# A four-layer graph network on one core: softmax weights left in PSUM, layer 1's table made and stored in four parts, two padding tiles skipped

## The chip, the cores and the metric

The program runs on one core of one Trainium2 chip. The metric is the device time of the whole program in microseconds, the median of several runs. The kernel before takes 4559.54 us (three runs, 4555.45 to 4560.89). All data are fp32.

## What is computed

6250 nodes carry rows of 128 numbers, and 100000 edges, sorted by their target `dst`, join them. Each of four layers first normalizes the rows, then clips them at zero, and adds to x what the layer makes of them:

```python
h = relu(layernorm(x))
# layer 0: attention with 4 heads of 32, softmax over the edges of each target node
scores = sum(q[src] * k[dst]) * 32 ** -0.5;  ex = exp(scores - max over dst)
x += sum_heads((segment_sum(v[src] * ex / den[dst], dst)) @ Wscale.T) + h
# layer 1: degree-normalized sum (norm = deg_inv[src] * deg_inv[dst]), product with the own row, W1, bias, leaky relu
m = norm * (h[src] + h[src] * h[dst] @ W1.T + b1);  x += leaky(segment_sum(m, dst))
# layers 2 and 3: eight relations; one row of h @ W[rel] for each edge, summed by dst
x += relu(segment_sum(gate * weight1 * (h @ W2[rel])[src], dst))
x += h + segment_sum((h @ W3[rel])[src], dst)
```

## The kernel before

Nodes lie in 49 tiles of 128 rows (`X`, in SBUF throughout), edges in 784 tiles of 128, of which 782 hold real edges and two hold padding. PE is TensorE, DVE is VectorE, ACT is ScalarE, POOL is GpSimd and SP is SyncE. Every layer makes a table in DRAM, and then goes over all edge tiles: POOL gathers the 128 source rows of a tile with one indirect DMA, PE multiplies them with a one-hot matrix of the targets, which sums the rows by target, and DVE adds the product to the window of `SUMS` to which the tile belongs.

**Layer 0** (attention) uses 832 tiles in 208 packs of four; eight packs are a block. The table `qv_d` has 256 numbers a row, q and v. POOL's gathers (L935) go into a ring of 15 packs; a gather waits for the landing of the pack four before and for `weighed` of the pack 15 before. DVE works in slots, one pack in each: `times` (L593, gathered q times the key rows that PE spread into PSUM), `spread` (L585), `total` (L601, the sum over each head), and, ten packs behind, `weigh` (L672: the v rows times `ex`, both in SBUF, into `vw`) and four `add_step` (L665). Once a block come the scans for the running maximum (L607 to L644). ACT makes the one-hot matrices (`hots`, L1041 and L1045), copies `ex` from PSUM into SBUF once a block (`weights`, L1067) and copies it into the 33rd column of each head of `vw` for each pack (`columns`, L1052), from which the softmax's denominator is summed. PE spreads the keys (L1248) and makes the sums (L1290, four PSUM banks in turn).

**From layer 0 to layer 1's table.** In 13 batches of four tiles POOL divides the sums (`p0_in`, L947), PE transposes them (L1323), ACT copies them back (`turned_copy`, L1101), PE multiplies with Wscale (L1330), and DVE adds to `X` (L757), takes statistics (L765) and makes four one-hot matrices for layers' extra tiles (L541 into `big`). After the last batch DVE ends the statistics of all 49 tiles (L516 to L521), ACT takes the root, DVE the scale and shift (L526, L527) and 1/sqrt(degree) (`dinv`, L779). Then ACT makes `H` of the first 26 tiles (L1107) and DVE that of the other 23 (L786, L791); DVE copies `dinv` into the table's last column (L788) and multiplies `H` by `dinv` in four parts of 13, 13, 13 and 10 tiles (L795); SP stores each (L1490), and loads the weights of layers 2 and 3 (L1492, L1493) and a list (L1499) behind them. POOL clears `SUMS` (`zero`, L942) once `dinv` is there. The first gather of layer 1 (L923) waits for all four stores.

**Passes of layers 1 to 3** (`sum_pass`, `gather`, `pass_rows`). For each of the 784 tiles DVE builds a one-hot matrix (L541) and adds (L715), PE multiplies (L1349), ACT copies one tile into `keep_g` (L1032) and writes the index column of the tile eight ahead (L1016). Everything has eight slots, so the gather of a tile waits for the product and the copy of the tile eight before. Fourteen tiles a pass (numbers 52 and 108 of each 112) are not gathered by POOL: SP fetches them with 128 DMAs of one row each (`help_gather`, L1511). That leaves 770 gathers. 48 more tiles follow in `extra_products` (L1314), with one-hot matrices `onehot_x`.

```python
            for slot in range(PACKS + LAG + 2):
                g, d = slot, slot - LAG
                adds = [lambda j=j: add_step(d - 1, j) for j in range(PACK)] if 0 <= d - 1 < PACKS else [lambda: None] * PACK
                if g < PACKS:
                    times(g)
                adds[0]()
```

## Time and profile before

| | us |
|---|---|
| median of three runs | 4559.54 |
| profiled execution, its own time | 4555.16 |
| span of the profiled execution | 4553.1 |
| PE, DVE, ACT, POOL busy | 2868.8, 2409.9, 1652.2, 3133.8 |

The span is the stretch from the first to the last instruction of one execution under the profiler; its own time is 2.06 us longer, and 4.4 us under the median. Busy time of POOL counts the making of a gather's DMA descriptors, not the transfer. A row of the page names line, engine and operation, what it writes and reads, how often it ran, its busy time and mean duration, and the idle time of the engine ahead of it with what ended that. Lines are those of the kernel before.

### The profile page before, as it was taken

How to read it: one execution, taken by the hardware profiler on the slowest of the kernel's cores; microseconds unless marked ns; L12 is line 12 of the kernel's file. 1: busy time of each engine (PE TensorE's matmuls, PEld its weight loads, DVE VectorE, ACT ScalarE, POOL GpSimd, SP SyncE). 2: the span in 40 equal slices, each digit the busy share in tenths (PEclk: the TensorE clock that was granted, in tenths of full speed). 3: DMA queues.
4: the chain of work that ended last, by engine and by line, in shares of the span. 5: the costliest groups of instructions: out<-in, count | busy, mean ns of one | idle time of the engine just before them, and what ended most of it. 6: DMA issues, size and time to landing. Idle time of an engine off the chain costs nothing.

```text
span 4553.1 us, 97683 instructions
## 1 busy us (share of the span) xinstructions
PE 2868.8 (63%) x9778; PEld 2034.1 (45%) x9778; DVE 2409.9 (53%) x7855; ACT 1652.2 (36%) x6665; POOL 3133.8 (69%) x3310
## 2 busy tenths in 40 slices
PE   5566666666636666666667666666667666666665
PEld 4455555555524444444444444444444344444444
DVE  6577777777654444444465444444446444444444
ACT  3244444444423333333355333333333333333332
POOL 3777777777447777777742777777772677777775
PEclk9667776777655555555588555555558655555555
DMA  4544444444232222222214222222224322222222
GB/s 139 135 130 129 129 130 130 130 128 129 61 60 55 56 55 55 55 55 55 55 71 177 55 55 55 55 55 55 55 54 156 114 55 55 55 55 55 55 55 68
DMA packets 210001, 373.35 MB, mean 82 GB/s; under 512 B 68219, under 2 KB 130429, under 8 KB 209454
## 3 DMA queue, kind: packets, MB, share of 16 engines
q0 software_dynamic: 114432, 262.84, 22.9%
q1 hardware_dynamic: 95022, 105.57, 7.8%
q14 instruction: 491, 4.02, 0.3%
q8 instruction: 56, 0.92, 0.1%
HBM read 301.27 MB, written 66.89 MB: 81 GB/s over the span
## 4 chain that ended last, share of the span: by engine, by line
PE 29%; DMA 28%; issue 21%; POOL 11%; DVE 7%; DVEq 2%; ACT 1%; POOLq 1%; SPq 1%; ACTq 0%
DMA span<-t_d,idx 24%; PE ps L1349 20%; POOL span L935 8%; PE ps L1375 2%; DMA span<-qv_d,idx 2%; POOL rows L935 2%; PE ps L1376 2%; DVE onehot L541 1%; PE ps L1290 1%; PE ps L1248 1%; DVE SUMS L665 1%; PE ps L1314 1%; DVEq L434 1%; POOL span L923 1%; DVE work L672 1%
## 5 line engine op out<-in xcount | busy, mean ns | idle before, releaser
L923 POOL DMA_INDIRECT span<-t_d,idx x2310 | 2182.5, 945 | 858.6 <-PE ps L1349 453.5
L1349 PE MATMUL ps<-span,onehot 128*128 128x128 f32 (+1 forms) x4704 | 1798.5, 489 | 1157.4 <-issue 644.9
L1349 PEld LDWEIGHTS ps<-span,onehot 128*128 128x128 f32 x4704 | 1173.6, 311 | 1783.3 <-issue 1073.1
L1032 ACT ACTIVATE rows<-span 128x128 f32 (+1 forms) x2352 | 729.9, 310 | 1984.8 <-DMA span<-t_d,idx 1937.7
L715 DVE TENSOR_TENSOR SUMS<-SUMS,ps 128x128 f32 (+1 forms) x2352 | 680.4, 289 | 1325.0 <-PE ps L1349 1312.5
L541 DVE TENSOR_SCALAR onehot<-iota_row,col 128x128 f32<-128x128 f32 x2352 | 752.0, 320 | 335.8 <-PE ps L1349 318.0
L935 POOL DMA_INDIRECT span<-qv_d,idx x672 | 665.1, 990 | 209.5 <-issue 194.7
L1248 PE MATMUL ps<-big,work 128*128 x1664 | 341.1, 368 | 270.6 <-DVE work L585 268.9
L1248 PEld LDWEIGHTS ps<-big,work 128*128 128x128 f32 x1664 | 292.0, 264 | 319.7 <-issue 319.7
L1016 ACT ACTIVATE idx<-col 128x1 int32 (+1 forms) x2310 | 429.1, 187 | 3.0 <-issue 0.8
L1041 ACT ACTIVATE onehot<-iota_row,near 128x128 f32<-128x128 f32 x832 | 284.9, 392 | 307.1 <-PE ps L1290 299.8
L1290 PE MATMUL ps<-work,onehot 128*128 128x133 f32 x1664 | 343.9, 370 | 34.0 <-DVE work L672 33.4
L1290 PEld LDWEIGHTS ps<-work,onehot 128*128 128x128 f32 x1664 | 308.1, 271 | 55.5 <-DVE work L672 54.9
L665 DVE TENSOR_TENSOR SUMS<-SUMS,ps 128x133 f32 x832 | 237.9, 286 | 58.7 <-PE ps L1290 36.3
L593 DVE TENSOR_TENSOR work<-span,ps 128x512 f32<-128x512 f32 x168 | 115.2, 686 | 196.2 <-DMA span<-qv_d,idx 166.2
L935 POOL DMA_INDIRECT rows<-qv_d,idx x160 | 156.6, 979 | 48.7 <-issue 46.0
L1045 ACT ACTIVATE onehot<-onehot,ones 128x512 f32<-128x512 f32 x208 | 150.1, 722 | 6.7
L601 DVE TENSOR_REDUCE score<-work 128x16 f32<-128x512 f32 x208 | 141.2, 679 | 0.1
L903 POOL TENSOR_TENSOR X<-X,work 128x128 f32 (+1 forms) x98 | 44.3, 454 | 114.9 <-ACT work L995 114.9
L672 DVE TENSOR_TENSOR work<-span,ex 128x512 f32<-128x512 f32 x168 | 115.2, 685 | 0.0
L585 DVE TENSOR_SCALAR work<-work,iota_col 128x512 f32<-128x512 bf16 x208 | 107.5, 517 | 0.3 <-issue 0.3
L1375 PE MATMUL ps<-work 128*128 128x512 f32 x196 | 106.5, 626 | 0.0
(200 smaller groups left out, 1691.2 us busy)
## 6 DMA issues: line engine op xcount, KB each, us to landing
span<-t_d SPq DMA_DIRECT2D x3584, 0.5 KB
t_d<-rows SPq DMA_DIRECT2D x98, 512.0 KB, 2.6
span<-t_d,idx POOLq DMA_INDIRECT x2310
span<-t_d SPq DMA_DIRECT2D x1792, 0.5 KB
work<-near_d SPq DMA_DIRECT2D x208, 128.0 KB, 3.2
span<-qv_d,idx POOLq DMA_INDIRECT x672, 2.9
qv_d<-rows SPq DMA_DIRECT2D x49, 128.0 KB, 1.7
rows<-qv_d,idx POOLq DMA_INDIRECT x160, 2.8
```

The source lines that it names most:

```text
L541: return v.tensor_scalar(where, iota_row[:], col[:, 0, bass.ds(step, 1)], col[:, 3, bass.ds(step, 1)] if weighted else None, ALU.is_equal, ...
L665: v.tensor_tensor(to, to, ps[2 + j][:, 0:ACCW].rearrange("p (a f) -> p a f", a=1), ALU.add).then_inc(att["added"], 1)
L715: v.tensor_tensor(SUMS[:, at, 0:width], SUMS[:, at, 0:width], ps[k % RING][:, 0:width].rearrange("p (a f) -> p a f", a=1), ALU.add).then_i ...
L923: g.indirect_dma_start(ring[:, k % RING, 0:width], None, table, bass.IndirectOffsetOnAxis(ap=idx[:, k % RING:k % RING + 1], axis=0)).then_ ...
L935: g.indirect_dma_start(held(b)[:, s % PACK, :], None, qv_d[:, :], bass.IndirectOffsetOnAxis(ap=idx0[:, s:s + 1], axis=0)).then_inc(att["ro ...
L1016: a.activation(idx[:, k % RING:k % RING + 1], col[:, kind, bass.ds(s, 1)], ACT.Copy).then_inc(q["idx"], 1)
L1032: a.activation(where[:, bass.ds(at, 1), 0:width], rows_in.rearrange("p (a f) -> p a f", a=1), ACT.Copy).then_inc(done, 1)
L1041: a.activation(onehot[:, s % RING, :], iota_row[:], ACT.Abs, scale=-1.0, bias=near[:, s:s + 1]).then_inc(att["distance"], 1)
L1248: t.matmul(ps[g % 2][:, j * F:(j + 1) * F], hotT[:, g % 2, j, :], K[:, bass.ds(at_step[g * PACK + j], 1), :].rearrange("p a f -> p (a f)") ...
L1290: t.matmul(ps[2 + j][:, 0:ACCW], onehot[:, s % RING, :], vw[:, g % 2, j, :], start=True, stop=True).then_inc(att["summed"], 1)
L1349: t.matmul(ps[k % RING][:, 0:width], onehot[:, k % RING, :], rows_in, start=True, stop=True).then_inc(g["summed"], 1)
L1375: t.matmul(ps[b][:], hT[:, k, :], w[:, 0:half, :].rearrange("p q f -> p (q f)"), start=True, stop=True)
```

## The change

**Softmax weights stay in PSUM.** `ex` is no longer a tile in SBUF: PE's transpose (`turn_back`) writes it into one of two PSUM banks, and DVE's `weigh` reads it there. ACT's `weights` and `columns` are gone: the table `qv_d` now has 264 numbers a row, in which a 1.0 stands behind each head's 32 numbers (POOL writes the ones into `qv_out` once), so `weigh` multiplies 33 columns a head and makes the denominator's column itself. A gathered row thus has 1056 bytes where it had 1024. For the banks, PE's sums take turns in three banks where they had four, and all small results of the scans go to one bank. The ring of the target lists (`near_b`) shrinks from four packs to three.

**Layer 1's table in four parts.** Within the 13 batches DVE ends the statistics of a part of 16, 16, 12 or 5 tiles as soon as its batches are through, and multiplies scale and shift by `dinv` (`part_scale`); ACT makes the table's tiles straight from `X` (`t_tile`), at most six behind each `turned_copy`, and SP stores each part. `dinv` is made ahead of the batches. `H` (49 tiles) and the 48 one-hot matrices `onehot_x` of layer 1 are now made by ACT within layer 1's pass (`beside`), one operation at tiles 0, 5 and 10 of every 16.

**Two padding tiles less.** Layers 1 to 3 go over 782 tiles, so POOL issues 768 gathers a pass. The assisted tiles stay 14.

```diff
-HROWS = 4
+HROWS = 3
+PASS_TILES = REAL_TILES
-PARTS = [(a, min(a + 13, NODE_TILES)) for a in range(0, NODE_TILES, 13)]
-H_PARTS = 2
+PART_ENDS = (3, 7, 10, BATCHES - 1)
+PARTS = [(a * TILES, min(b * TILES + TILES, NODE_TILES)) for a, b in zip((0, 4, 8, 11), PART_ENDS)]
+T_LAG = 3
+T_BURST = 6
+QVW = 2 * HEADS * HW
...
-        qv_d = dram("qv_d", (NPAD, 2 * F))
+        qv_d = dram("qv_d", (NPAD, QVW))
...
+        ex = [ps[5 + k][:, 0:P].rearrange("p (h t) -> p h t", h=HEADS) for k in range(2)]
+        BANK_S, SUM_BANKS = 7, 3
...
             def weigh(g):
-                v.wait_ge(att["weights"], b + 1)
+                v.wait_ge(att["back"], b + 1)
-                v.tensor_tensor(vw[:, g % 2, :, 0:HEADS * HW].rearrange("p j (h e) -> p j h e", h=HEADS)[:, :, :, 0:HDIM],
-                                held(g)[:, :, F:2 * F].rearrange("p j (h d) -> p j h d", h=HEADS),
-                                ex[:, b % 2, :, t:t + PACK].rearrange("p h t -> p t h").unsqueeze(3).to_broadcast([P, PACK, HEADS, HDIM]),
+                v.tensor_tensor(vw[:, g % 2, :, 0:HEADS * HW].rearrange("p j (h e) -> p j h e", h=HEADS), rows_of(g, 1),
+                                ex[b % 2][:, :, t:t + PACK].rearrange("p h t -> p t h").unsqueeze(3).to_broadcast([P, PACK, HEADS, HW]),
                                 ALU.mult).then_inc(att["weighed"], 1)
...
+            def part_scale(n):
+                a, b = PARTS[n]
+                v.wait_ge(act_step, ROOTS[1] + n)
+                link(v.reciprocal(rstd[:, a:b], ln[:, 3, a:b]))
+                link(v.scalar_tensor_tensor(shift[:, a:b], ln[:, 0, a:b], -0.5, rstd[:, a:b], ALU.mult, ALU.mult))
+                v.tensor_tensor(t_scale[:, 0, a:b], rstd[:, a:b], dinv[:, a:b], ALU.mult)
+                link(v.tensor_tensor(t_scale[:, 1, a:b], shift[:, a:b], dinv[:, a:b], ALU.mult), f"part{n}")
...
+            for b in range(BATCHES + 1):
+                if b < BATCHES:
+                    add_x(b, b % 2, b // 2, min(TILES, NODE_TILES - b * TILES))
+                if b - 2 in PART_ENDS:
+                    part_scale(PART_ENDS.index(b - 2))
+                if b:
+                    stats_x(b - 1, (b - 1) % 2, (b - 1) // 2, min(TILES, NODE_TILES - (b - 1) * TILES))
+                if b - 1 in PART_ENDS:
+                    norm_stats(p0["stats"], *PARTS[PART_ENDS.index(b - 1)])
+            part_scale(len(PARTS) - 1)
...
+            g.wait_ge(s_code, 32)
+            g.memset(qv_out, 1.0).then_inc(s_zeroed, 1)
...
-            def columns(g):
-                a.wait_ge(att["weights"], b + 1)
-                a.activation(vw[:, g % 2, :, 0:HEADS * HW].rearrange("p j (h e) -> p j h e", h=HEADS)[:, :, :, HDIM],
-                             ex[:, b % 2, :, t:t + PACK].rearrange("p h t -> p t h"), ACT.Copy).then_inc(att["wcol"], 1)
-            def weights(b):
-                a.wait_ge(att["back"], b + 1)
-                a.activation(ex[:, b % 2].rearrange("p h t -> p (h t)"), ps[6][:, P:2 * P], ACT.Copy).then_inc(att["weights"], 1)
...
+            def t_tile(s):
+                a.activation(Tst[:, s, 0:F], X[:, s, :], ACT.Relu, bias=t_scale[:, 1, s:s + 1],
+                             scale=t_scale[:, 0, s:s + 1]).then_inc(s_t1, 1)
+            for b in range(BATCHES):
+                turn(b, b % 2, b // 2, min(TILES, NODE_TILES - b * TILES))
+                if b - T_LAG in PART_ENDS:
+                    n = PART_ENDS.index(b - T_LAG)
+                    part_root(n)
+                    ready = PARTS[n][1]
+                for s in range(made, min(made + T_BURST, ready)):
+                    t_tile(s)
...
+            def h_tile(s):
+                a.activation(H[:, bass.ds(s, 1), :], X[:, bass.ds(s, 1), :], ACT.Relu, bias=shift[:, bass.ds(s, 1)],
+                             scale=rstd[:, bass.ds(s, 1)]).then_inc(s_h1, 1)
+            def extra_far(s):
+                a.activation(onehot_x[:, bass.ds(s, 1), :], iota_row[:].unsqueeze(1), ACT.Abs, scale=-1.0,
+                             bias=col[:, 0, bass.ds(s + EDGE_TILES, 1)]).then_inc(s_extra_far, 1)
+            def extra_near(s):
+                a.wait_ge(s_extra_far, s + 1)
+                at = onehot_x[:, bass.ds(s, 1), :]
+                a.activation(at, at, ACT.Relu, scale=-1.0, bias=ones[:, 0:1]).then_inc(s_extra_hot, 1)
+            def beside(s, k, r, *_):
+                n = r * (ROUND // 16) + k // 16
+                if k % 16 == 0:
+                    h_tile(n)
+                elif k % 16 in (5, 10) and not (isinstance(n, int) and n >= EXTRA):
+                    (extra_far if k % 16 == 5 else extra_near)(n)
...
-                    if s >= PACK:
-                        t.wait_ge(att["added"], s - PACK + 1 + (s - PACK) // SPAN + 1)
-                    t.matmul(ps[2 + j][:, 0:ACCW], onehot[:, s % RING, :], vw[:, g % 2, j, :], start=True,
+                    if s >= SUM_BANKS:
+                        t.wait_ge(att["added"], s - SUM_BANKS + 1 + (s - SUM_BANKS) // SPAN + 1)
+                    t.matmul(ps[2 + s % SUM_BANKS][:, 0:ACCW], onehot[:, s % RING, :], vw[:, g % 2, j, :], start=True,
...
-            for n, (a, b) in enumerate(PARTS[H_PARTS:] + PARTS[:H_PARTS]):
-                sp.wait_ge(s_t1, n + 1)
+            for a, b in PARTS:
+                sp.wait_ge(s_t1, b)
                 sp.dma_start(t1[:, a:b, :], Tst[:, a:b, :]).then_inc(s_t1d, 16)
```

Three places where the order moves. ACT between layer 0 and layer 1's pass, before (`span<-ps` is `turned_copy`, `span<-X` makes `H`; the middle copies stand in a loop):

```order
L1101 ACTIVATE span<-ps 128x512 [waits p0_prod,p0_turned]
L123 REGISTER_ALU
L123 COMPARE_AND_BRANCH
L1101 ACTIVATE span<-ps 128x128 [waits p0_prod,p0_turned]
L987 ACTIVATE ln<-ln 128x49 [waits dve_step]
L1107 ACTIVATE span<-X,shift,rstd 128x128 [waits dve_step]
```

and in the changed kernel from the second part on (L1095 is `turned_copy`, L1102 the root of a part, L1107 `t_tile`):

```order
L1102 ACTIVATE ln<-ln 128x16 [waits dve_step]
L1107 ACTIVATE rows<-X,t_scale 128x128 [waits dve_step] x6
L1095 ACTIVATE span<-ps 128x512 [waits p0_prod,p0_turned]
L1107 ACTIVATE rows<-X,t_scale 128x128 [waits dve_step] x6
L1095 ACTIVATE span<-ps 128x128 [waits p0_prod,p0_turned]
L1107 ACTIVATE rows<-X,t_scale 128x128 [waits dve_step] x4
L1102 ACTIVATE ln<-ln 128x12 [waits dve_step]
L1107 ACTIVATE rows<-X,t_scale 128x128 [waits dve_step] x12
L1102 ACTIVATE ln<-ln 128x5 [waits dve_step]
L1107 ACTIVATE rows<-X,t_scale 128x128 [waits dve_step] x5
```

The table's tiles now stand between the copies for which PE waits, and 17 of them behind the last copy. DVE in the same place of the changed kernel, around the end of the second part (L767 adds to `X`, L775 statistics, L531 is the step that was L520):

```order
L775 BN_STATS stats<-X 128x6 x3
L527 TENSOR_TENSOR ln<-stats 128x16 [waits p0_stats]
L528 TENSOR_TENSOR ln<-stats 128x16 [waits dve_step]
L529 TENSOR_TENSOR ln<-stats 128x16 [waits dve_step]
L530 TENSOR_TENSOR ln<-ln 128x16 [waits dve_step]
L531 TENSOR_SCALAR ln<-ln 128x16 [waits dve_step]
L532 SCALAR_TENSOR_TENSOR ln<-ln 128x16 [waits dve_step]
L767 TENSOR_TENSOR X<-X,ps 128x512 [waits p0_prod,dve_step]
L787 RECIPROCAL rstd<-ln 128x16 [waits act_step]
L788 SCALAR_TENSOR_TENSOR shift<-ln,rstd 128x16 [waits dve_step]
L789 TENSOR_TENSOR t_scale<-rstd,dinv 128x16 [waits dve_step]
L790 TENSOR_TENSOR t_scale<-shift,dinv 128x16
```

Ten short steps of a part now stand between the batches' additions, three times, where they stood once behind all.

## Rows read from the trace of the kernel before

**Rows 1.** Stretches of the trace: busy us (count) by engine, PE clock, DMA share, GB/s.
```profile
120.00:1196.00 1076.00, 691.89 (x3482) 611.77 (x3483) 771.83 (x2087) 454.94 (x1290) 821.66 (x832) 0.71 0.49 129
1196.00:1242.00 46.00, 28.46 (x108) 23.66 (x106) 27.84 (x83) 25.69 (x65) 0.32 (x1) 0.54 0.03 4
1242.00:1320.00 78.00, 21.80 (x147) 19.35 (x147) 51.65 (x154) 18.54 (x48) 18.74 (x15) 0.65 0.38 54
1320.00:2284.00 964.00, 600.78 (x1566) 390.70 (x1566) 407.80 (x1562) 314.61 (x1545) 726.27 (x770) 0.50 0.26 55
2461.00:3426.00 965.00, 597.50 (x1566) 390.71 (x1566) 445.90 (x1562) 314.56 (x1545) 726.78 (x770) 0.50 0.22 55
```

**Rows 2.** The costliest groups: busy us, mean ns, idle before and its releaser.
```profile
L923 POOL DMA_INDIRECT span<-t_d,idx x2310 | 2182.5, 945 | 858.6 <-PE ps L1349 453.5
L935 POOL DMA_INDIRECT span<-qv_d,idx x672 | 665.1, 990 | 209.5 <-issue 194.7
L593 DVE TENSOR_TENSOR work<-span,ps 128x512 f32<-128x512 f32 x168 | 115.2, 686 | 196.2 <-DMA span<-qv_d,idx 166.2
L672 DVE TENSOR_TENSOR work<-span,ex 128x512 f32<-128x512 f32 x168 | 115.2, 685 | 0.0
```

**Rows 3.** Line L935 alone: min/median/max ns of its gathers.
```profile
L935 POOL DMA_INDIRECT span<-qv_d,idx x672: 942/946/1370, 120.6 to 1189.4; - x168
```

**Rows 4.** Timeline of POOL in layer 0: start us, us, idle before.
```profile
187.77 1.30 POOL L935 DMA_INDIRECT rows<-qv_d,idx  x1 [0.30 <-issue]
...
1184.07 1.29 POOL L935 DMA_INDIRECT span<-qv_d,idx  x1 [0.30 <-issue]
```

**Rows 5.** Timeline of DVE at the same two moments.
```profile
187.56 0.69 DVE L672 TENSOR_TENSOR work<-span,ex 128x512 f32<-128x512 f32 x1
...
1183.86 0.69 DVE L672 TENSOR_TENSOR work<-rows,ex 128x512 f32<-128x512 f32 x1
```

**Rows 6.** Timeline from layer 0's last sum to layer 1's first gather.
```profile
1246.86 0.69 DVE L757 TENSOR_TENSOR X<-X,ps 128x512 f32<-128x512 f32 x1 [5.38 <-PE ps L1330]
...
1261.49 0.60 ACT L1101 ACTIVATE span<-ps 128x512 f32<-128x512 f32 x1 [1.54 <-PE ps L1323]
...
1266.99 0.86 DVE L541 TENSOR_SCALAR big<-iota_row,col 128x128 f32 x4
...
1276.10 0.29 DVE L765 BATCH_NORM_STATS2 stats<-X 128x6 f32<-128x128 f32 x1
...
1279.07 10.10 ACT L1107 ACTIVATE span<-X,shift,rstd 128x128 f32<-128x128 f32 x26 [0.85 <-DVE shift L527]
...
1279.84 5.63 DVE L788 COPY rows<-dinv 128x49 f32<-128x49 f32 x1
1279.86 5.54 POOL L942 MEMSET SUMS<- 128x6517 f32 x1 [15.64 <-DVE dinv L779]
...
1293.24 6.90 DVE L795 TENSOR_TENSOR rows<-span,dinv 128x1664 f32<-128x1664 f32 x4
1295.16 9.50 SPq L1490 DMA_DIRECT2D t_d<-rows  x4
...
1319.38 0.99 POOL L923 DMA_INDIRECT span<-t_d,idx  x1 [33.98 <-DMA t_d<-rows]
```

**Rows 7.** Timeline ahead of layer 3: POOL's clearing and one short DVE step.
```profile
3454.41 5.53 POOL L942 MEMSET SUMS<- 128x6517 f32 x1 [31.65 <-DVE X L842]
...
3456.70 3.28 DVE L520 TENSOR_SCALAR ln<-ln 128x49 f32<-128x49 f32 x1
```

**Rows 8.** Timeline of SP's queue: layer 1's first row fetched by SP.
```profile
1322.81 0.33 SPq L1511 DMA_DIRECT2D span<-t_d  x1
```

**Rows 9.** Timeline of ACT and POOL around layer 1's first assisted tile.
```profile
1387.38 0.31 ACT L1032 ACTIVATE rows<-span 128x129 f32 x1 [1.22 <-DMA span<-t_d]
...
1393.09 0.94 POOL L923 DMA_INDIRECT span<-t_d,idx  x1 [0.30 <-ACT idx L1016]
```

**Rows 10.** Line L923 within layer 1: min/median/max ns, first and last start.
```profile
L923 POOL DMA_INDIRECT span<-t_d,idx x770: 940/944/1007, 1319.4 to 2279.7; - x193
```

More of the change, by code:

```diff
@@ L984, in root @@
             def root(n):
-                a.wait_ge(dve_step, mark[f"var{n}"])
+                a.wait_ge(dve_step, mark[f"var{n if n == 0 else n + len(PARTS) - 1}"])
                 a.activation(ln[:, 3, :], ln[:, 3, :], ACT.Sqrt).then_inc(act_step, 1)
@@ new lines, in t_tile @@
+            def t_tile(s):
+                a.wait_ge(dve_step, mark[f"part{next(n for n, (lo, hi) in enumerate(PARTS) if lo <= s < hi)}"])
+                a.activation(Tst[:, s, 0:F], X[:, s, :], ACT.Relu, bias=t_scale[:, 1, s:s + 1],
+                             scale=t_scale[:, 0, s:s + 1]).then_inc(s_t1, 1)
+            turn, made, ready = turned_copy(p0), 0, 0
+            for b in range(BATCHES):
[6 more added lines that the diff above has]
+                    t_tile(s)
+                made = max(made, min(made + T_BURST, ready))
@@ new lines, in _ @@
+            for n, (lo, hi) in enumerate(PARTS):
+                if hi > ready:
+                    part_root(n)
+                for s in range(max(made, lo), hi):
+                    t_tile(s)
+            def h_tile(s):
[4 more added lines that the diff above has]
+                             bias=col[:, 0, bass.ds(s + EDGE_TILES, 1)]).then_inc(s_extra_far, 1)
@@ L1114, in scaled @@
+            pass_rows(g1, 1, F + 1, beside)
             def scaled(rows8, wait, done, scale):
```

170 lines of the change are left out of this document (73 added, 97 removed).

## The prediction

> **What bounds the kernel now.** I read the stretches first, then the costliest groups, then the timeline where the groups left a question. The stretches show one pattern four times: in layer 0 and in each pass POOL is busy 75% of the time and no other engine more than 72%. That is not slack. In a pass 770 gathers start between 1319.4 and 2279.7 [rows 10], one every 1.249 us: 0.944 us to make the descriptors and 0.30 us until the next, whoever is named as releaser [rows 4, 9]. DVE, PE and ACT wait for landed rows. So POOL's issue of gathers sets the passes, and the only ways to gain there are fewer or shorter gathers. Layer 0 is the same: 832 gathers in 1076 us [rows 1]. Between the last sum of layer 0 and layer 1's first gather there is a second kind of stretch, 78 us in which POOL is busy for 18.74 [rows 1]: a chain over DVE, ACT and SP's stores, which ends at 1319.38 [rows 6].
>
> **The change, part by part.** *The weights in PSUM.* Copies on ACT go (L1052, L1067), but ACT is busy 454.94 of 1076 us [rows 1] and DVE never waits ahead of L672 [rows 2], so that is worth nothing by itself. What I think it is worth lies on POOL. The gathers of layer 0 have a median of 946 ns and a maximum of 1370 [rows 3], but sum to 821.66 us [rows 1]; 832 x 0.946 is 787.1, so 34.6 us are in stretched ones. In the passes there are hardly any: mean 945, maximum 1007 [rows 2, 10]. I counted 177 gathers over 970 ns in the timeline, and asked what DVE ran at their start: in 119 it was L672 (28.2 of the 34.6 us), in 31 L585 (4.1 us). The first and the last of the long ones stand in [rows 4, 5]: L672 starts 0.21 us ahead of the gather, which then takes 1.30 and 1.29 us. Of the 122 gathers that started while an L672 ran, 119 were stretched; of the 134 that started while L593 ran, 4 were. L593 has the same form, 128x512, and takes the same time, 686 against 685 ns [rows 2]; the difference is that L672 reads two tiles in SBUF, L593 one in SBUF and one in PSUM. The change gives L672 the operands of L593. I take **-28.2 us**; the ends are -34.6 (no stretch is left) and 0 (it was something else in L672). It counts in full, since each gather's start follows the end of the one before by 0.30 us.
>
> `weigh` grows from 512 to 528 numbers: 685 ns x 16/512 is 0.02 us at most, on 208 packs 4.5 us of DVE, covered by its 304 us of idleness in 1076 [rows 1]; only in the last 11 packs after the gathers it lies on the chain, 0.2 us. Here the rows say that an operand in PSUM costs DVE nothing (L593 against L672, [rows 2]). The Trainium skill, "VectorE: DVE Perf Modes", section on the TRN2 errata, has a higher fixed cost for a source in PSUM, 120 against 58 cycles at 0.96 GHz: by it, an estimate, each `weigh` is 65 ns longer, the tail would cost 0.7 us instead of 0.2, and the sum 0.5 us more. The measured pair decides for me.
>
> Three sum banks for four: the fourth product of a pack now waits for the first addition of the next slot. That addition comes 2 us ahead of the one that reads the fourth product, so nothing waits; I bound it by 0 and 0.3 us (one wait) x 11 in the tail, and take 0. The shorter ring of target lists still loads three packs, 15 us, ahead. The 1.0s take POOL about 1 us at a time when it waits for ACT. 0 for each.
>
> *The table.* Before: the additions start at 1246.86, the statistics end at 1276.39, ACT starts on `H` at 1279.07, the table is multiplied until 1300.14, and the gather starts at 1319.38 [rows 6]. After: DVE's 29.5 us lose twelve groups of one-hots, each 0.86 us with 0.08 of overlap [rows 6], 9.3 us; each of three parts inside adds the short steps that stood between 1276.39 and 1279.07, at most 2.7 us with the root, I take 2.4, 7.2 us. And POOL's clearing of `SUMS` (5.54 us, L942) now runs as soon as the last `p0_in` is done, about 1266, in the middle of DVE's loop. [Rows 7] show what that does: L520, which takes 0.19 us elsewhere, took 3.28 and ended with the clearing. The second part's L520 falls there: I take 4.5 us (ends 0 and 5.5). Last statistics: 1246.9 + 29.5 - 9.3 + 7.2 + 4.5 = 1278.8, plus 2.7 for the last part's chain is 1281.5. ACT is later: it can start tiles when part 0 is scaled, about 1257 (five batches in), and then has 7 copies x 0.60, 49 tiles x 0.39 (10.10/26) [rows 6] and the roots, 24.3 us, so 1281.3 if it never waits; it does wait for the second part, which comes after the clearing, about 8 us. So the last tile ends at **1290** (ends 1282 and 1296). From there to the gather: the four stores of 3.24 MB were issued from 1295.16 on and the gather went at 1319.38, so at least 134 KB a us; the third part (0.79 MB, issued about 1286) and the fourth (0.33 MB) need 8.4 us, so land about 1295, and with the latency and POOL's start the first gather is at **1297** (ends 1289 and 1304). That is **-22.4 us** (-30 to -15). `dinv`'s copy (L788, 5.63 us because it ran beside the clearing [rows 6]) now lies ahead of the first batch, beside POOL's products, where DVE waits for PE anyway: 0.
>
> SP's hand-fetched tiles: SP fetched its first row 3.4 us after the first gather [rows 8, 6]. The tile was ready at 1387.38, and the gather that waits for it went at 1393.09 [rows 9], so SP may come 5 us later without a stall. SP issues the last store's followers in up to 18 us (1304.66 to 1322.81), from 1290.4, so it starts by 1308.5, 11.5 us after the gather: a stall of at most 3.1 us, less since its queue is half drained; I take **+1**.
>
> ACT's 145 operations within the pass (`H` and the one-hots, 0.39 each, 57 us) fit in the 649 us it is idle [rows 1]; the index it writes is eight tiles, 10 us, ahead. 0; if they were not covered, at most 57.
>
> *Two tiles.* 2 x 1.249 us x 3 passes [rows 10] = **-7.5 us**; the tail after the last gather is the same.
>
> Sum: -28.2 + 0.2 - 22.4 + 1 - 7.5 = -56.9. Against the profiled execution's 4555.16 that is 4498.3; the median of the runs lies 4.4 above it, so **4502.7**, say 4502.
>
> **The rivals.** *A: the stretch is no matter of the operand.* L672 also writes a strided tile that the change keeps. Then the 28.2 us stay: 4531. Against: 119 of 122 with L672, 4 of 134 with L593. Chance 0.12. *B: the table gains little.* ACT's bursts of six tiles (2.3 us) stand ahead of the copy that PE waits for, and DVE's additions wait for PE, so the batches stretch; or the last part, as now, ends after everything. If the last tile comes at 1300 the gain is 12 instead of 22: 4513. Chance 0.10. *C, slower: the 1056-byte rows.* Every gather of layer 0 moves rows that are no multiple of 512 bytes. Layer 1's rows have 516 bytes where the others have 512, and the DMA engines' share rose from 0.22 to 0.26 for the same tiles [rows 1], 18%. If POOL's issue grew like that, 0.17 us x 832 is 141 us: 4644; from 69 ns a gather (56.9/832) the change loses. Against: POOL's own time for 516 bytes is 944 ns, as for 512 and for 1024 [rows 2, 10], and layer 0's DMA share of 0.49 would become 0.58, far from a bound. Chance 0.04. The Trainium skill, "DMA: Bandwidth & Descriptors", section on how a descriptor splits into AXI transactions, has a row that starts off a 256-byte boundary fetch bytes it does not use; by it, an estimate, such a row costs up to 40 beats where 1024 bytes cost 32, a quarter more of the engines' time, and 0.61 for the share would still bind nothing.
>
> **How the numbers follow.** My forecast has 0.72, A 0.12, B 0.10, C 0.04, and 0.02 is for a stall that eats the gain to the last. Low end: -34.6, -30, -7.5 and no stall at SP is 4487; high end: A, 4531. No change is told from one by about 0.2%, 9 us. Faster 0.94, same 0.02, slower 0.04.
>
> **What would show it.** Gathers of layer 0: mean near 950 ns, 832 of them within about 1048 us. The first gather of layer 1 about 50 us after the first addition to `X` (before 72.5, [rows 6]), one step L531 of several us beside the clearing, tiles behind the last copy. Passes of 768 gathers at 1.249. I am wrong if L935's mean stays at 988, if POOL's median gather is longer than 950, or if gathers of a pass are more than 0.30 us apart beside ACT's new work.

## The result, and the profile after

The changed kernel takes 4495.91 us (median of four runs, 4493.74 to 4498.27) where the kernel before took 4560.22 beside it: a ratio of 0.9859, 95% interval 0.9847 to 0.9871, 64.3 us less. The profiled executions say 4555.16 and 4494.36, 60.8 less; the prediction had 56.9 less between such executions, and 4502 for the median. Here are the stretches that answer to [rows 1]; columns are the length, then busy time and instructions of PE, its weight loads, DVE, ACT and POOL, then TensorE's granted clock, the DMA share and GB/s:

```profile
core 0: us, PE busy (x) PEld busy (x) DVE busy (x) ACT busy (x) POOL busy (x), PEclk, DMA share, GB/s
120.00:1168.00 1048.00, 700.70 (x3487) 604.10 (x3488) 770.55 (x2087) 446.77 (x1068) 794.28 (x832) 0.74 0.55 136
1168.00:1214.00 46.00, 27.58 (x103) 22.58 (x101) 27.99 (x83) 24.12 (x54) 0.00 (x0) 0.52 0.04 4
1214.00:1272.00 58.00, 23.82 (x147) 21.91 (x147) 33.37 (x110) 27.90 (x75) 18.68 (x15) 0.65 0.41 70
1272.00:2230.00 958.00, 594.92 (x1557) 388.41 (x1558) 395.47 (x1555) 362.53 (x1684) 724.11 (x768) 0.50 0.26 55
2411.00:3368.00 957.00, 592.73 (x1557) 388.33 (x1557) 451.40 (x1555) 313.23 (x1539) 723.06 (x768) 0.50 0.22 55
```

POOL's 832 gathers of layer 0 need 794.28 us instead of 821.66, and the stretch is shorter by the same 28. The stage of the table is 58 us for 78. ACT has 48 us more in layer 1's pass, the work that was moved there, and the pass is no longer for it. The costliest groups, to be held against [rows 2, 3] (L945 is the gather of layer 0, L933 that of the passes, L604 `times`, L683 `weigh`, L596 `spread`), and the gather's extremes:

```profile
L933 POOL DMA_INDIRECT span<-t_d,idx x2304 | 2175.1, 944 | 848.9 <-PE ps L1389 449.5
L945 POOL DMA_INDIRECT span<-qv_d,idx x672 | 641.8, 955 | 209.9 <-issue 190.4
L604 DVE TENSOR_TENSOR work<-span,ps 128x512 f32<-128x512 f32 x168 | 115.3, 686 | 179.6 <-DMA span<-qv_d,idx 140.1
L945 POOL DMA_INDIRECT rows<-qv_d,idx x160 | 152.6, 954 | 48.7 <-issue 45.4
L683 DVE TENSOR_TENSOR work<-span,ps 128x528 f32<-128x528 f32 x168 | 117.1, 697 | 0.0
L596 DVE TENSOR_SCALAR work<-work,iota_col 128x512 f32<-128x512 bf16 x208 | 105.4, 507 | 0.3 <-issue 0.3
```

```profile
L945 POOL DMA_INDIRECT span<-qv_d,idx x672: 942/946/1627, 119.9 to 1161.5; - x168
L945 POOL DMA_INDIRECT rows<-qv_d,idx x160: 942/946/1179, 181.4 to 1166.5; - x160
```

Minimum and median of a gather are what they were, 942 and 946 ns, with rows of 1056 bytes; the mean fell from 988 to 955. I counted again in the timeline, which shows hundredths of a us, so that "above 970 ns" is 0.98 or more and "above 960 ns" 0.97 or more: 118 gathers start while `weigh` runs and none of them is above 970 ns (before, 119 of 122). Of the 56 long ones that are left, 36 start beside `spread`, 4.9 us in all.

In the table's stage the timeline answers to [rows 6] (a row is start, duration, engine, line; in brackets the idle time before it and what ended it):

```profile
1214.09 2.05 POOL L957 TENSOR_TENSOR onehot<-SUMS,rden 128x512 f32<-128x512 f32 x2 [46.67 <-DVE dtmp L760]
1219.26 0.69 DVE L767 TENSOR_TENSOR X<-X,ps 128x512 f32<-128x512 f32 x1 [3.06 <-PE ps L1370]
...
1227.74 1.05 POOL L957 TENSOR_TENSOR onehot<-SUMS,rden 128x512 f32 x1 [0.20 <-issue]
1227.84 0.99 DVE L529 TENSOR_TENSOR ln<-stats 128x16 f32<-128x16 f32 x1
...
1240.26 5.54 POOL L952 MEMSET SUMS<- 128x6517 f32 x1
1241.10 0.19 DVE L529 TENSOR_TENSOR ln<-stats 128x16 f32<-128x16 f32 x1
1241.53 4.29 DVE L531 TENSOR_SCALAR ln<-ln 128x16 f32<-128x16 f32 x1
1246.06 0.22 ACT L1102 ACTIVATE ln<-ln 128x16 f32<-128x16 f32 x1 [5.88 <-DVE ln L532]
1250.26 2.40 ACT L1107 ACTIVATE rows<-X,t_scale 128x128 f32<-128x128 f32 x6
1250.40 2.08 PE L1370 MATMUL ps<-wsT,span 128*128 128x128 f32 x8 [8.51 <-ACT span L1095]
...
1261.91 2.03 ACT L1107 ACTIVATE rows<-X,t_scale 128x128 f32<-128x128 f32 x5 [0.80 <-DVE t_scale L790]
1271.73 0.99 POOL L933 DMA_INDIRECT span<-t_d,idx  x1 [25.94 <-DMA t_d<-rows]
```

From the first `p0_in` to the first gather there are 57.6 us where [rows 6] had 77.7. L531 is the step that the prediction named: it waits out the clearing, 4.29 us, and ACT, PE and DVE's additions wait behind it. The additions to the last tile take 44.7 us.

The rest is at the ends of the passes. Before, from the last gather of layer 1's pass:

```profile
2279.67 0.94 POOL L923 DMA_INDIRECT span<-t_d,idx  x1 [0.30 <-issue]
...
2282.33 0.31 ACT L1032 ACTIVATE rows<-span 128x129 f32 x1 [1.19 <-DMA span<-t_d,idx]
2284.20 0.31 ACT L1032 ACTIVATE rows<-span 128x129 f32 x1 [1.56 <-DMA span<-t_d,idx]
```

and after:

```profile
2229.45 0.94 POOL L933 DMA_INDIRECT span<-t_d,idx  x1 [0.30 <-issue]
...
2231.36 0.31 ACT L1044 ACTIVATE rows<-span 128x129 f32 x1 [0.18 <-ACT rows L1044]
2233.09 0.31 ACT L1044 ACTIVATE rows<-span 128x129 f32 x1 [1.41 <-DMA span<-t_d,idx]
```

ACT copies a tile when it has landed, so its last copy dates the last landing. It starts 4.53 us behind the start of the last gather before (4.85 and 4.56 in the other passes), 3.64 after (3.32 and 3.60). All 128 rows of a padding tile are row 0 of the table.

### The profile page after: what moved, and what is told of

The parts are those of the page before. It is cut to its first block, busy times and chain, and to the rows that moved or that the text cites. A ratio compares the mean times of both kernels' runs of the same rounds, so it can differ in the third digit from the quotient of the medians.

```text
span 4492.5 us, 96156 instructions
## 1 busy us (share of the span) xinstructions
PE 2868.4 (64%) x9766; PEld 2024.6 (45%) x9766; DVE 2393.5 (53%) x7799; ACT 1698.1 (38%) x6590; POOL 3100.0 (69%) x3305
## 4 chain that ended last, share of the span: by engine, by line
PE 32%; DMA 24%; issue 21%; DVE 9%; POOL 8%; DVEq 3%; ACT 1%; POOLq 1%; ACTq 0%; SPq 0%
PE ps L1389 21%; DMA span<-t_d,idx 21%; POOL span L945 7%; PE ps L1415 2%; PE ps L1330 2%; DMA span<-qv_d,idx 2%; PE ps L1416 2%; PE ps L1288 2%; DVE onehot L552 2%; DVEq L445 1%; DVE SUMS L676 1%; POOL rows L945 1%; PE ps L1354 1%; POOL span L933 1%; DVE SUMS L725 1%
## 5 line engine op out<-in xcount | busy, mean ns | idle before, releaser
L933 POOL DMA_INDIRECT span<-t_d,idx x2304 | 2175.1, 944 | 848.9 <-PE ps L1389 449.5
L945 POOL DMA_INDIRECT span<-qv_d,idx x672 | 641.8, 955 | 209.9 <-issue 190.4
L1330 PE MATMUL ps<-work,onehot 128*128 128x133 f32 x1664 | 373.3, 372 | 197.1 <-DVE SUMS L676 173.8
L1053 ACT ACTIVATE onehot<-iota_row,near 128x128 f32<-128x128 f32 x832 | 303.0, 396 | 381.1 <-PE ps L1330 371.9
L604 DVE TENSOR_TENSOR work<-span,ps 128x512 f32<-128x512 f32 x168 | 115.3, 686 | 179.6 <-DMA span<-qv_d,idx 140.1
L945 POOL DMA_INDIRECT rows<-qv_d,idx x160 | 152.6, 954 | 48.7 <-issue 45.4
L683 DVE TENSOR_TENSOR work<-span,ps 128x528 f32<-128x528 f32 x168 | 117.1, 697 | 0.0
L596 DVE TENSOR_SCALAR work<-work,iota_col 128x512 f32<-128x512 bf16 x208 | 105.4, 507 | 0.3 <-issue 0.3
```

The source lines that it names most:

```text
L933: g.indirect_dma_start(ring[:, k % RING, 0:width], None, table, bass.IndirectOffsetOnAxis(ap=idx[:, k % RING:k % RING + 1], axis=0)).then_ ...
L945: g.indirect_dma_start(held(b)[:, s % PACK, :], None, qv_d[:, :], bass.IndirectOffsetOnAxis(ap=idx0[:, s:s + 1], axis=0)).then_inc(att["ro ...
L1053: a.activation(onehot[:, s % RING, :], iota_row[:], ACT.Abs, scale=-1.0, bias=near[:, s:s + 1]).then_inc(att["distance"], 1)
L1330: t.matmul(ps[2 + s % SUM_BANKS][:, 0:ACCW], onehot[:, s % RING, :], vw[:, g % 2, j, :], start=True, stop=True).then_inc(att["summed"], 1)
```

## The experiments

Each run has its ratio to the kernel before on the same chip. The changed kernel itself had 0.9859 in the first comparison and 0.9877 in a second one (b0), so differences of 10 us and less are read from the stretches of the traces. "The stage" is the time from the first `p0_in` to layer 1's first gather. None of them leaves out work.

**e1: `weigh` reads two tiles in SBUF again.**

```diff
-HROWS = 3
+HROWS = 2
...
-        ex = [ps[5 + k][:, 0:P].rearrange("p (h t) -> p h t", h=HEADS) for k in range(2)]
+        ex = [ex_s[:, k] for k in range(2)]
+            def weights(b):
+                a.wait_ge(att["back"], b + 1)
+                a.activation(ex_s[:, b % 2].rearrange("p h t -> p (h t)"), ps[5 + b % 2][:, 0:P], ACT.Copy).then_inc(att["weights"], 1)
```

> The changed kernel with one thing undone: ACT copies each block's weights from PSUM into an SBUF tile again, and `weigh` reads them there; it keeps its 33 columns a head, the 1056-byte rows and the three sum banks (the target lists' ring shrinks from three packs to two to make room). My theory, that the stretch comes from a DVE instruction with both inputs in SBUF: the gathers of layer 0 go from 794.4 us back to about 822 us in sum (mean 988 ns), some 120 of them above 970 ns start while `weigh` runs, and the kernel is 27 us slower than the changed one, about 4523. Rival (the stretch went with the other parts: the width, the strided tile, the columns that ACT no longer writes): the sum stays at 794 us and the time at 4496. Rival (the ring of two lists, or the copy on the chain): gathers at 794 us in sum but gaps above 0.33 us between them.

Measured: 4530.02 us, ratio 0.9924 (0.9908 to 0.9941), 25 us more than b0. The groups of layer 0, and one place in the timeline:

```profile
L946 POOL DMA_INDIRECT span<-qv_d,idx x672 | 664.8, 989 | 209.2 <-issue 191.6 <-DVE work L684 12.8 <-DMA qv_d<-rows 4.8
L946 POOL DMA_INDIRECT rows<-qv_d,idx x160 | 158.7, 992 | 48.7 <-issue 45.4 <-DVE work L684 3.4
L684 DVE TENSOR_TENSOR work<-span,ex_s 128x528 f32<-128x528 f32 x158 | 110.9, 702 | 0.0
```

```profile
705.35 0.70 DVE L684 TENSOR_TENSOR work<-span,ex_s 128x528 f32<-128x528 f32 x1
705.69 1.19 POOL L946 DMA_INDIRECT span<-qv_d,idx  x1 [0.31 <-issue]
```

The gathers sum to 823.5 us, 115 of the 124 that start beside `weigh` are stretched (29.1 us), and no gap is above 0.33. One operand moved, with the width, the strides and the banks left alone, brings the whole stretch back; ACT's copy and the shorter ring, which came with it, leave no gap. Rival A is out.

The rows also show what the gather waits for: the end of the DVE instruction. The gather above ends at 706.88, 0.83 us behind the end of its `weigh` at 706.05, and those of [rows 4, 5] end 0.82 and 0.81 us behind theirs. All 119 before and all 115 here lie between 0.81 and 0.83 us, although they took up to 1.37 us. Beside `spread` and beside the one-hots of the passes the stretched gathers of all fourteen traces (565 and 1472 above 970 ns) give the same 0.81 to 0.83 us. So a stretched gather is one that stood until DVE's instruction was through.

**e2 and e3: 784 tiles, and 784 tiles with different rows in the padding.**

```diff
-PASS_TILES = REAL_TILES
+PASS_TILES = EDGE_TILES
```

and in e3 also

```diff
-            g.memset(RI[:, :, 1:3, :], 0)
+            for kind in (1, 2):
+                g.iota(RI[:, :, kind, :], [[0, CHUNKS], [1, P]], base=0, channel_multiplier=0)
```

> The changed kernel with layers 1 to 3 over 784 tiles again. By the prediction's term (two gathers at 1.249 us, three passes, the tail the same) it is 7.5 us slower, about 4503. By the two traces it is more: from the last gather of a pass to its last product there were 4.48 us before and 3.58 after, and from the first gather of a pass to the first of the next 2.5 + 1.25 us less; so 3 x 3.75 = 11.3 us slower, about 4507, and the last product of layer 1's pass comes 4.5 us behind the last gather.

> As the run with 784 tiles, and the source and relation numbers of the padding edges are 0 to 127 by their place in the tile where they were all 0, so that the last two gathers read 128 different rows instead of one row 128 times (the products with padding stay zero). If the slow landing of the last gathers comes from reading one row 128 times, the last product comes 3.6 us behind the last gather again, each pass gains 0.9 us on the run with 784 tiles, and the whole is 8.5 us slower than the changed kernel, about 4504. Rival (it is the place at the end of the pass, or the assisted tile 780 beside it): still 4.5 us, and 11.3 us slower, 4507.

Measured: 4514.39 us, ratio 0.9893 (0.9876 to 0.9909), and 4508.84, 0.9880 (0.9863 to 0.9896); beside the changed kernel's second comparison, b0, 9 and 4 us more. In e2 the last copy comes 4.18, 4.14 and 4.09 us behind a pass's last gather, in e3 2.55, 2.56 and 2.56:

```profile
2239.46 0.94 POOL L934 DMA_INDIRECT span<-t_d,idx  x1 [0.30 <-issue]
2240.81 0.31 ACT L1045 ACTIVATE rows<-span 128x129 f32 x1 [0.96 <-DMA span<-t_d,idx]
2242.01 0.31 ACT L1045 ACTIVATE rows<-span 128x129 f32 x1 [0.89 <-DMA span<-t_d,idx]
```

So the copy behind a gather that names one row 128 times comes 1.6 us later than behind one that names 128 rows, and e3 was even faster at the end than the changed kernel: the last real tile has 32 edges and 96 places of padding, all row 0. The tail was not "the same": it depends on the indices of the last tile. The whole times can't be held against the two expectations to a few us, since e2 and e3 also have more stretched gathers in layer 3's pass (169 and 177) than b0 (18).

**e4: `spread` in steps of two.**

```diff
-                v.tensor_scalar(hotT[:, g % 2].rearrange("p j n -> p (j n)"), near_b[:, g % HROWS, :], iota_col[:, 0:1], None,
+                v.tensor_scalar(hotT[:, g % 2].rearrange("p j n -> p (j n)").rearrange("p (c e) -> p e c", e=2),
+                                near_b[:, g % HROWS, :].rearrange("p (c e) -> p e c", e=2), iota_col[:, 0:1], None,
```

> The changed kernel, with `spread` (128x512, one input, bf16 in SBUF, 507 ns) going over its row in steps of two numbers, both in what it reads and in what it writes; the values are the same. In the changed kernel 36 of 57 gathers that start while it runs are stretched, 4.9 us in all. Theory: the instruction runs in a faster form (507 ns for 512 numbers, where an instruction on 512 fp32 numbers from SBUF takes 680) and holds in it what POOL needs; in steps of two it takes about 680 ns, the stretched gathers beside it go, layer 0's gathers sum to about 790 us, and the kernel is 4 to 5 us faster, 4492. Rival: the steps of two change nothing, or the stretch comes with the bf16 input whatever its pace: sum 794 us and 4496, or a little slower, as DVE has 0.17 us more in each of 208 packs.

Measured: 4503.41 us, ratio 0.9873 (0.9857 to 0.9890).

```profile
L596 DVE TENSOR_SCALAR work<-work,iota_col 128x512 f32<-128x512 bf16 x208 | 104.1, 500 | 0.3 <-issue 0.3
```

It takes 500 ns as before, and 37 of the 54 gathers beside it are stretched, 5.3 us. A miss: the steps don't change the form of the instruction, so the run says nothing against the theory either. p1 asks the question in another way.

**t1: POOL's clearing behind the second part's statistics.**

```diff
-            zero([(dve_step, mark["dinv"]), (p0["inn"], BATCHES)])
+            zero([(dve_step, mark["var2"]), (p0["inn"], BATCHES)])
```

> The changed kernel, with POOL's clearing of `SUMS` (5.54 us) behind the second part's statistics instead of beside them. Times are counted from the start of the first `p0_in`, from which the changed kernel takes 57.6 us to the first gather of layer 1, 20.1 less than before. Theory (the prediction's term of 4.5 us, measured as 4.29 in step L531 of the second part): L531 takes 0.18 us, everything behind it comes 4.1 us earlier, and the first gather comes 53.5 us behind. Rival: the clearing now runs beside the scaling of the second part (L787 to L790) or its additions, and blocks one of those for some 4 us: 57 to 58 again. On the whole 4 us of 4500, too little for the ratio; the trace decides.

Measured: 4500.94 us, ratio 0.9866 (0.9850 to 0.9883); the stage takes 51.35 us, 6.3 less.

```profile
1213.58 2.05 POOL L957 TENSOR_TENSOR onehot<-SUMS,rden 128x512 f32<-128x512 f32 x2 [46.26 <-DVE dtmp L760]
...
1239.56 0.18 DVE L531 TENSOR_SCALAR ln<-ln 128x16 f32<-128x16 f32 x1
...
1240.00 5.53 POOL L952 MEMSET SUMS<- 128x6517 f32 x1 [1.85 <-DVE ln L532]
1240.58 0.25 DVE L787 RECIPROCAL rstd<-ln 128x16 f32<-128x16 f32 x1
1240.86 0.17 DVE L788 SCALAR_TENSOR_TENSOR shift<-ln,rstd 128x16 f32<-128x16 f32 x1
...
1264.93 0.99 POOL L933 DMA_INDIRECT span<-t_d,idx  x1 [19.40 <-DMA t_d<-rows]
```

L531 is 0.18 again, and the steps that now run beside the clearing are not held up. One of them, the reciprocal L787, has a single input like L531. The last tile is ready 44.3 us behind the first `p0_in` instead of 49.9, which is the step's 4.1 us and 1.5 that the engines behind it had lost, and the gather follows it by 7.1 us instead of 7.8.

**t2: the root a batch later, three tiles in a burst** (with t1's edit).

```diff
-T_LAG = 3
-T_BURST = 6
+T_LAG = 4
+T_BURST = 3
```

> The clearing late as above, and ACT takes a part's root four batches behind it instead of three, and makes at most three of the table's tiles behind each copy instead of six. In the changed kernel PE waited 5.9 and 8.5 us for a copy that stood behind a root and six tiles (rival B of the prediction: ACT's bursts stretch the batches). If that is what makes the batches long, PE's waits shrink to 2 us or less, the last tile comes 4 us earlier than in the run with the late clearing alone, and the first gather 50 us behind the first `p0_in`. Rival (ACT's work is the bound whatever its order, 49 tiles x 0.39 and 13 copies): the same 53.5 us. Rival (DVE's scaling of a part now waits for the root): later than 53.5.

Measured: 4496.47 us, ratio 0.9850 (0.9833 to 0.9866); the stage takes 47.49 us (1220.82 to 1268.31), 3.9 less than t1. Within the batches PE now waits 2.4 us at most. So ACT's roots and bursts had stretched the batches, rival B's mechanism, by some 4 us.

**t3: one part** (49 tiles behind the last batch, stored in four pieces; the clearing behind the statistics).

```diff
-PART_ENDS = (3, 7, 10, BATCHES - 1)
+PART_ENDS = (BATCHES - 1,)
+PARTS = [(0, NODE_TILES)]
+STORES = [(0, 16), (16, 32), (32, 44), (44, NODE_TILES)]
```

> The changed kernel with the statistics of all 49 tiles ended once, behind the last batch, and all 49 tiles made by ACT after that; SP still stores them in four pieces (16, 16, 12, 5 tiles) as they come, and the clearing waits for the statistics. It keeps the rest of what the change did to this stage: tiles straight from `X`, and `H` and the one-hots within the pass. Theory (splitting the statistics is what gains the 20 us): the first gather comes as late as the tiles do, 49 x 0.39 = 19.1 us behind the scaling, which is not before 25 us behind the first `p0_in`; with 7 us for the last store 52 us at the least, and above 57.6 if the parts pay. Rival (the parts cost as much in waits as they hide, and the gain comes from what the stage lost): 51 to 56 us, the changed kernel's 57.6 or less.

Measured: 4502.22 us, ratio 0.9864 (0.9847 to 0.9880).

```profile
1240.79 5.53 POOL L953 MEMSET SUMS<- 128x6517 f32 x1 [7.64 <-DVE ln L533]
1242.22 18.94 ACT L1108 ACTIVATE rows<-X,t_scale 128x128 f32<-128x128 f32 x49 [1.22 <-DVE t_scale L791]
1270.47 0.99 POOL L934 DMA_INDIRECT span<-t_d,idx  x1 [24.15 <-DMA t_d<-rows]
```

The stage takes 54.23 us from 1216.24: 3.4 less than in the changed kernel, whose parts were to overlap all this, and 2.9 more than in t1, which also clears late. So the four parts as the change has them, with the clearing beside them, cost more in waits than they hide; with the clearing late in both, the parts are worth 2.9 us. No run has one part with the early clearing, so how the 3.4 us divide between the parts and the clearing isn't shown. The 20 us come in the main from the rest of that edit: no one-hots among the additions, no `H`, one operation for a tile of the table instead of two. Which of these earns how much was not tested.

**p1: the one-hots of the passes made from numbers in PSUM.**

```diff
-                one_hot(onehot[:, k, :], s, weighted).then_inc(sig, 1)
+                one_hot(onehot[:, k, :], s, weighted, ps[7][:, 0:P]).then_inc(sig, 1)
```

> The changed kernel, in whose passes DVE makes the one-hot matrices (L552, 128x128) from a row of numbers in PSUM instead of SBUF; for the bank that it takes, PE's products take turns in four banks instead of eight. In the last four runs some gathers of the passes were stretched (64, 5 and 134 above 960 ns in the three passes of one of them), and where I looked all had started while L552 ran. Theory (an instruction of DVE with all its operands in SBUF holds something that the making of descriptors needs, one in PSUM doesn't): no pass has more than a handful of gathers above 960 ns, and each pass of 768 gathers takes 957.5 us from first to last where those took 960.8, 957.9 and 964.0, so 9 us less in all on the same chip. Rival (a fault of other work): the same counts. Rival (four banks are too few): gaps above 0.33 us between gathers and slower.

Measured: 4491.88 us, ratio 0.9841 (0.9825 to 0.9858). Layer 3's pass in t1 and in p1, from one comparison on one chip:

```profile
L933 POOL DMA_INDIRECT span<-t_d,idx x768 | 730.5, 951 | 243.6 <-issue 188.1 <-PE ps L1389 38.7 <-DMA t_d<-rows 9.8
L552 DVE TENSOR_SCALAR onehot<-iota_row,col 128x128 f32<-128x128 f32 x777 | 240.5, 310 | 122.6 <-PE ps L1389 115.9 <-issue 4.0
```

```profile
L938 POOL DMA_INDIRECT span<-t_d,idx x768 | 724.7, 944 | 243.7 <-issue 179.6 <-PE ps L1394 45.8 <-DMA t_d<-rows 9.8
L552 DVE TENSOR_SCALAR onehot<-ps,col 128x128 f32<-128x128 f32 x777 | 269.7, 347 | 123.7 <-PE ps L1394 113.3 <-issue 7.8
```

From first to last gather the passes take 957.5, 957.6 and 957.7 us where t1 has 960.5, 958.6 and 963.4. One gather a pass is above 960 ns, and it is the first of the pass, which takes 0.96 to 0.99 us in every kernel; t1 has 62, 17 and 121. The whole times don't isolate it: t1's stage is 5.2 us shorter, the medians have p1 ahead by 9.1 us, and the two profiled executions have t1 ahead by 1.5. The passes are the evidence. DVE's instruction by itself, in the same two passes:

```profile
L552 DVE TENSOR_SCALAR onehot<-iota_row,col x777: 278/286/525, 3505.5 to 4464.0; 128x128 f32<-128x128 f32 x195
L552 DVE TENSOR_SCALAR onehot<-ps,col x777: 343/346/353, 3512.7 to 4465.6; 128x128 f32<-128x128 f32 x195
```

At the median it is 60 ns longer, which costs nothing here. The mean grew by 37 only, because with the numbers in SBUF some of these instructions are long too (up to 525 ns, and none above 353 in p1). p1 also has PE's products in four banks instead of eight, and no run separates the two; that they matter is unlikely, since what the gathers waited for in t1 was the end of DVE's instruction.

How many gathers a kernel of the first form has stretched differs from run to run (layer 3's pass: 19 in the changed kernel's first profile, 18 in b0, 5 in b1, and 119 to 177 in e1 to e4 and t1 to t3). The traces say when it happens: in the passes of layers 1 and 3 almost every stretched gather starts 90 to 140 ns behind the start of a one-hot, and a gather that starts so is mostly stretched. In layer 3's pass the changed kernel has 19 such starts and 18 of them stretched, b0 24 and 18, b1 5 and 4, t1 150 and 121, e3 209 and 175; p1 has 146 and none. So what varies is how often the two engines meet at that distance, and what shifts it from one kernel to another stays open. b2 has 16 such starts and b3 28, so p1 is the stronger test.

**b0 to b3: the changed kernel again, and versions put together.** b1 has the table's stage with t1's and t2's edits, three parts, DVE making the last seven tiles and six stores; b2 adds p1's edit and e3's padding; b3 also moves the two weight loads behind the table's landing.

```diff
+PART_ENDS = (3, 7, BATCHES - 1)
+STORES = [(0, 8), (8, 16), (16, 24), (24, 32), (32, 42), (42, NODE_TILES)]
+BY_DVE = 42
...
+            sp.wait_ge(s_t1d, 16 * len(STORES))
             sp.dma_start(w2[:], W2.rearrange("r d f -> d r f")).then_inc(s_w23, 16)
```

> The changed kernel itself, unedited, as the measure for the two beside it on the same chip: 0.9859 of the kernel before; 57.6 us from the first `p0_in` to layer 1's first gather; some 60 to 130 stretched gathers in layer 3's pass, as on the last chip, or a handful, as in its first profile.

> The table's stage with what the last runs showed: the clearing late; a part's root four batches behind and at most three tiles behind each copy; the last two parts joined (16, 16 and 17 tiles); DVE makes the last seven tiles while ACT makes the others; SP stores in six pieces of 8, 8, 8, 8, 10 and 7 tiles. The run with lag four took 47.5 us from the first `p0_in` to the gather, of which ACT made the last 17 tiles behind two roots (0.9 us of waiting each) until 40.3, and the store took 7.2. Theory (the last root and ACT's tiles end the stage): the joined part and DVE's seven tiles end 3 us earlier, and the store of 7 tiles lands sooner as the others have left before: 42 to 45 us, 13 to 15 us less than the changed kernel. Rival (the stores are bound by their bytes, 3.24 MB at some 174 KB/us behind the first): the first piece leaves 20 us behind the first `p0_in` instead of 25.6, so 20 + 19 + 2 = 41 at the least; then the tiles don't matter. Rival (six stores cost SP's queue more than they bring): 47 or later.

> As the run beside it, and in addition the one-hot matrices of the passes made from numbers in PSUM, and the padding edges' source numbers spread over 128 rows (the last real tile holds 96 of them). Expected on top of it: passes of 957.6 us on this chip too, where the changed kernel's are up to 6 us longer (3 to 9 us in all); the last product of a pass 2.5 us behind the last gather instead of 3.3 to 3.6 (3 x 0.9 = 2.7 us). Together with the table 19 to 26 us less than the changed kernel: about 4473 if that is 4496. Rival for the padding: on the run with 784 tiles the whole pass end came from full padding tiles, and the last real tile's 32 edges set its landing: nothing from that part.

> The last kernel (all parts together), with SP's two loads of 512 KB (the weights of layers 2 and 3) behind the landing of the table instead of right behind its last store. In the last run the last tile was made at 36.2 us behind the first `p0_in` and the last store, 451 KB, took 9.2 us to land, while four stores of 516 KB ahead of it took 4.8 at the median; the two loads were issued 0.6 and 2.1 us behind it. Theory (the loads take the DMA engines' time from the last store): it lands in 5 to 6 us, and the first gather comes 43 us behind the first `p0_in` instead of 46.8; the whole 3.5 us less, 0.1% that only the trace can tell. Rival (the last store waits for the rows of the stores ahead of it in the same queue): it still takes 9 us, and the stage 46.8. Rival (SP is late with the first hand-fetched tile): a gap above 0.33 us between gathers near tile 60 of layer 1.

| | us | ratio (95%) | stage |
|---|---|---|---|
| b0 | 4505.10 | 0.9877 (0.9861 to 0.9892) | 57.5 |
| b1 | 4494.50 | 0.9853 (0.9838 to 0.9868) | 48.4 |
| b2 | 4489.77 | 0.9843 (0.9829 to 0.9856) | 46.8 |
| b3 | 4479.58 | 0.9828 (0.9815 to 0.9842) | 46.2 |

b3 beats both kernels; its interval lies below that of the changed kernel in either comparison. But the expectations for the stage were missed three times. b1 has 48.4 us where 42 to 45 were expected; b2 is 15.3 us faster than b0 where 19 to 26 were expected; and b3 has 46.2 where 43 were expected. b3's median is 10.2 us under b2's, of which the stage gives 0.6: it ran on another chip, and the intervals of the two ratios overlap. The last tile is made 36 us behind the first `p0_in` in b2, 4 us sooner than in t2, and the gather comes only 0.7 sooner than t2's, in b1 0.9 later. The stores set the end now. From a store's issue to its landing, minimum, median and maximum of six, in b2 and then in b3:

```profile
DMA to landing us min/median/max: 4.6/5.5/9.2
```

```profile
DMA to landing us min/median/max: 4.3/4.6/7.0
```

The last store, 451 KB, took 9.2 us with the weight loads right behind it and 7.0 without them, where I expected 5 to 6. So the loads took some 2 us of it. The stage shows only 0.6 of that, since in b3 the last tile is made 1.6 us later, at 37.8. For the rest the traces have a candidate that was not tested: the store ahead of the last one waits for the same tile of ACT's, so SP issues the two, 645 and 451 KB, 0.5 us apart (36.2 and 36.7 us behind the first `p0_in` in b2), although DVE's seven tiles are ready at 34.9. The table's last third thus leaves at once. In b2 and b3 the last copy of a pass mostly lies 2.7 us behind the last gather (b2: 2.73, 2.65, 2.70; b3: 3.16, 2.68, 2.54; b0: 3.69, 3.33, 3.24), and their passes have no gather above 960 ns but the first.

## Why the prediction was right, and where it was not

**The weights in PSUM: right in cause and size.** -28.2 us predicted, -27.4 measured in the gathers' sum, and the whole of it between the first and the last gather of layer 0 (1073.9 us before, 1046.5 after). e1 shows the cause: the operand's place, and with it that the gather stands until DVE's instruction ends. The Trainium skill, "SBUF — State Buffer", section on who interferes with whom, has DVE and GpSimd share a pair of ports that one instruction holds to its end, and a DVE instruction with two inputs in SBUF take part of it. This case's rows agree for the short steps: L529, two inputs in SBUF, takes 0.99 us beside POOL's product, which reads SBUF, and 0.19 beside the clearing, which only writes. L531 has one input and takes 4.29 beside the clearing, and the copy L788 took 5.63 in [rows 6], while the reciprocal L787, with one input too, takes 0.25 (t1). The same section counts copies and `tensor_scalar`, but no reciprocal, among the operations that can take the whole pair, and these three rows agree. The section also reports an instruction of two inputs that did not stall a DMA of GpSimd's; e1's 115 of 124 say that here it does.

**`weigh`'s width and place: right.** 697 ns against `times`'s 686, so 0.02 us at most for 16 more numbers. A `weigh` with both inputs in SBUF takes 702 ns in e1, no less. The 65 ns that the Trainium skill, "VectorE: DVE Perf Modes", section on the TRN2 errata, made of a source in PSUM, an estimate, don't show in either pair. In p1 the short instruction grows by about as much, 286 to 346 ns at the median; whether that is the same fixed cost or a slower form, no run tells. Last gather to first `p0_in`: 47.2 us before, 47.6 after; +0.2 was predicted. With three banks PE waits 174 us for DVE's additions ahead of its sums, beside the gathers; between two `weigh` of the tail there are 2.93 us where there were 2.92.

**The table: right in the sum, wrong in what earns it.** -22.4 predicted, -20.1 measured. The clearing's block was sized at 4.5 us for its one step and measured at 4.29; with it gone, t1 gained 6.3. Rival B was given a chance as if it were all or nothing; in fact it holds in part, 3.9 us by t2. The step that failed is the picture of parts that ACT can start at once: it took ACT's 24.3 us of work as running beside additions that lose nothing by it, where each root waits for DVE, each copy for a burst, and each addition for a copy. Counted from the first addition, the last statistics were put at 31.9 us and came at 38.1, and the last tile was put at 43.1 and came at 44.7. The 8 us that the prediction allowed for one wait of ACT's covered what it had left out of DVE's loop, so that the sum is near is in part luck. t3 shows that the rest of the edit gives the gain without the parts, which add 2.9 us to it once the clearing is late (t1).

**SP's tiles: +1 predicted, 0 measured.** No gap between gathers of a pass is above 0.32 us. ACT's moved work costs nothing, as predicted.

**Two tiles: mis-sized.** -7.5 predicted, -12.9 measured: -9.0 from first to last gather of the three passes (two periods each are -7.5; the rest is layer 3's pass, which has 19 stretched gathers where it had 45), and -3.9 behind the last gathers. "The tail after the last gather is the same" was the false step: e2 and e3 give its price, the landing of a gather that reads one row 128 times.

**Rival C: out.** The descriptors of 1056-byte rows take 946 ns as those of 1024; the DMA share rose from 0.49 to 0.55, where 0.58 was worked out from the rows of the passes.

**From the profiled execution to the median.** The prediction added 4.4 us, as before; the changed kernel's median lies 1.5 above its profiled execution. With the 3.9 us that the sum was short, this is the difference between 4502.7 and 4495.91.

The terms add up: -0.6 (start) -27.4 +0.4 -20.1 -9.0 -3.9 = -60.6 us, the difference of the two spans.

## What to carry to other kernels

Where POOL makes descriptors all the time, look at what DVE runs at the start of each long gather, and at when the gather ends against that instruction's end, not at the mean: moving one operand of one instruction to PSUM gave 27 us, and doing the same for a short one made the three passes 9.6 us shorter in a kernel where it collided. Splitting a stage into parts pays only if each engine's order lets the parts flow; before trusting the overlap, run the one-part version with all else the same. And padding indices should name different rows.

## What the runs showed that I had not expected

- Behind the start of a gather that names one row 128 times, ACT's copy comes after 4.1 us (e2), behind one that names 128 different rows after 2.55 (e3).
- A stretched gather ends 0.81 to 0.83 us behind the end of the DVE instruction beside it, for `weigh`, `spread` and the one-hots alike and however long the gather took.
- POOL's clearing of 5.54 us holds up DVE's L531, which reads one SBUF tile and writes SBUF, for 4.29 us, but neither a reciprocal (0.25) nor steps with two inputs (0.17; both t1). POOL's products hold up steps with two inputs (L529, 0.99).
- With the same instructions in the passes, 5 to 177 gathers of layer 3 were stretched, from kernel to kernel, as more or fewer of them started 90 to 140 ns behind a one-hot; with the row of numbers in PSUM it was none but the pass's first in each of three kernels.
- The same kernel differed by 9 us between two comparisons (4495.91 and 4505.10), the kernel before by 2 (4560.22 and 4562.39), so the ratios differ by 0.2%.
